# Weight loads issued without waiting for the four indirect gathers, in an attention and feed-forward kernel

## What was changed

The three waits of SyncE ahead of the loads of w1 and the fourth ahead of the rest of ff1 are gone, and with them the semaphores, the four memsets and their tile. The order of the loads in SyncE's queue is as before.

```diff
-    rest = sb("wait_carrier", [P, NV], FP32)
...
-    gx_issued, gc_issued = each("gx_issued"), each("gc_issued")
...
             load(0, 0)
             load(0, 1)
             sp.dma_start(w0[:], A["w0"]).then_inc(w0_in, 16)
-            sp.wait_ge(gx_issued[0], 1)
             load_w1(0)
-            sp.wait_ge(gx_issued[1], 1)
             load_w1(1)
             load(0, 2)
-            sp.wait_ge(gc_issued[0], 1)
             load_w1(2)
-            sp.wait_ge(gc_issued[1], 1)
             for j in range(3, len(LOADS)):
                 load(0, j)
...
                     in_offset=bass.IndirectOffsetOnAxis(ap=idx[:, t, :], axis=0)).then_inc(xn_in[t], 16)
-                nc.gpsimd.memset(rest[:, t:t + 1], 0.0).then_inc(gx_issued[t], 1)
...
                     in_offset=bass.IndirectOffsetOnAxis(ap=idx[:, OT + t, :], axis=0)).then_inc(cg_in[t], 16)
-                nc.gpsimd.memset(rest[:, OT + t:OT + t + 1], 0.0).then_inc(gc_issued[t], 1)
```

## The computation

```python
# x: (4, 512, 512), ctx_512: (4, 512, 128)
def gat_layer(x, adj, W, a_self, a_neigh, b):
    feat = einsum('nf,hfo->hno', x, W)
    e = leaky_relu(attn_self[:, :, None] + attn_neigh[:, None, :], 0.2)
    e = e + MASK_VAL * (1.0 - adj)[None, :, :]
    alpha = softmax(e, axis=-1)
    out = einsum('hnm,hmo->hno', alpha, feat) + b[:, None, :]
    return elu(concat_heads(out))

def _weight_quant(w):                       # needs the mean of |w| over all of w
    scale = 1.0 / clip(mean(abs(w)), 1e-05)
    return clip(round(w * scale), -1.0, 1.0) / scale

x = x + vmap(two gat_layers)(ctx_512, layernorm(x), W0, ..., W1, ...)
x = x + bitlinear(silu(bitlinear(layernorm(x), ffW1)), ffW2)   # 512 -> 2048 -> 512
```

## Where the time went without the edit

| | |
|---|---|
| time, median of 3 runs | 78.87 us (78.5 to 79.18) |
| profiled execution | 78.86 us, span of its slowest core 77.1 us (cores 73.4 to 77.1) |
| busy | PE 50.9 us, DVE 47.2, ACT 38.4, POOL 37.4 |
| DMA | 11.75 MB, 152 GB/s over the span |
| queue of the hardware loads | 10.75 MB; of the indirect gathers 0.66 MB |
| chain that ended last | PE 23%, DVE 22%, DMA 20%, POOL 18% |

### Profiler output for the unedited kernel

The page is one execution under the profiler, slowest core; times in us unless marked ns, Lnnn a source line. Parts: engine busy times, 40 slices in busy tenths (PEclk is TensorE's granted clock), DMA queues, the critical chain, the costliest instruction groups (busy, mean ns, idle before and its releaser), DMA issues.

```text
span 77.1 us, 766 instructions; the slowest of 8 cores (73.4 to 77.1 us)
## 1 busy us (share of the span) xinstructions
PE 50.9 (66%) x202; PEld 22.4 (29%) x202; DVE 47.2 (61%) x95; ACT 38.4 (50%) x66; POOL 37.4 (48%) x58
## 2 busy tenths in 40 slices
PE   0039799502929999999969843869992986890000
PEld 0023113001809241544424220325640632440000
DVE  2177236186005492659999799887999949764000
ACT  0923059193003830078899993499999494000000
POOL 4907800509780000000899993548869999420000
PEclk9999999996555555899999999999999999999755
DMA  0978999852499989999999500000000000003300
GB/s 15 264 134 199 308 351 328 259 149 70 70 283 287 342 298 370 230 327 336 304 311 358 204 4 0 9 0 0 0 0 0 0 0 0 0 0 147 125 17 0
DMA packets 4177, 11.75 MB, mean 152 GB/s; under 512 B 549, under 2 KB 553, under 8 KB 4170
## 3 DMA queue, kind: packets, MB, share of 16 engines
q1 hardware_dynamic: 3744, 10.75, 44.9%
q0 software_dynamic: 224, 0.66, 3.5%
q10 hardware_dynamic: 202, 0.27, 1.1%
HBM read 11.15 MB, written 0.52 MB: 152 GB/s over the span
## 4 chain that ended last, share of the span: by engine, by line
PE 23%; DVE 22%; DMA 20%; POOL 18%; issue 4%; ACT 3%; DVEq 0%; ACTq 0%; POOLq 0%
DMA x_neighbours<-in_x,idx 10%; POOL w1q L618 8%; PE bank L738 7%; DMA ctx_gathered<-in_ctx,idx 6%; PE bank_pair L774 5%; POOL w2q L618 5%; PE bank L795 4%; DMA x_own<-in_x 3%; DVE h_block_max L1088 3%; DVE w1q L1041 3%; POOL h_rounded L664 3%; PE bank_pair L729 3%; PE bank L718 3%; DVE place L995 2%; DVE w2q L1048 2%
## 5 line engine op out<-in xcount | busy, mean ns | idle before, releaser
L712 PE MATMUL bank<-clock_fill 128*128 128x512 bf16 x40 | 11.1, 422 | 0.0
L774 PE MATMUL bank_pair<-w1q,xqT 128*128 128x512 bf16 x32 | 7.7, 380 | 2.8 <-DVE w1q L1041 2.7
L738 PE MATMUL bank<-w,hT 128*128 128x512 f32 x16 | 9.4, 731 | 0.0
L618 POOL TENSOR_SCALAR w1q<-ff_raw,w_scale 128x1024 bf16<-128x1024 f32 x6 | 8.6, 1455 | 0.0
L1003 DVE TENSOR_REDUCE w_sums<-ff_raw 128x1 f32<-128x1024 f32 x6 | 7.2, 1211 | 2.0 <-DMA ff_raw<-in_ff 2.0
L795 PE MATMUL bank<-w2q,hqT 128*128 128x512 bf16 x32 | 7.5, 379 | 1.3 <-DVE w2q L1053 0.9
L612 POOL TENSOR_TENSOR x_rstd<-x_var_eps,neg_half 128x1 f32<-128x1 f32 x2 | 1.5, 758 | 13.8 <-DVE x_var_eps L1062 13.8
L889 ACT ACTIVATE w2q<-ff_raw 128x1024 bf16<-128x1024 f32 (+1 forms) x6 | 7.1, 1187 | 0.0
L715 PE MATMUL bank_pair<-chunk_select,b 4*128 4x512 f32 x4 | 3.7, 1089 | 5.0 <-DMA b<-in_b 5.0
L618 POOL TENSOR_SCALAR w2q<-ff_raw,w_scale 128x1024 bf16<-128x1024 f32 x5 | 6.8, 1368 | 0.4 <-DVE w_scale L1030 0.3
L922 ACT ACTIVATE hidden<-bank_pair,x_offset,x_dequant 128x1024 f32<-128x1024 f32 (+1 forms) x5 | 5.0, 1027 | 2.5 <-PE bank_pair L774 2.4
(11 more groups left out here) (118 smaller groups left out, 94.9 us busy)
## 6 DMA issues: line engine op xcount, KB each, us to landing
ff_raw<-in_ff SPq DMA_DIRECT2D x14, 512.0 KB, 10.0
ff_raw<-in_ff SPq DMA_DIRECT2D x4, 256.0 KB, 13.0
w<-in_w SPq DMA_DIRECT2D x3, 256.0 KB, 4.9
x_own<-in_x SPq DMA_DIRECT2D x2, 256.0 KB, 3.5
w<-in_w SPq DMA_DIRECT2D x1, 512.0 KB, 7.4
ctx<-in_ctx SPq DMA_DIRECT2D x1, 256.0 KB, 16.8
out<-result SPq DMA_DIRECT2D x1, 256.0 KB, 2.0
out<-result ACTq DMA_DIRECT2D x1, 256.0 KB, 2.1
```

Source lines behind the costliest of these rows:

```text
L618: nc.gpsimd.tensor_scalar(piece(wq, i, j), piece(raw, i, j), wscale[:, i:i + 1], ROUNDW, ALU.mult, ALU.add).then_inc(rounded[i]["pool"], 1)
L712: nc.tensor.matmul(unused[:], fill[:, 0:P], fill[:], start=True, stop=True)
L738: last = nc.tensor.matmul(ps_g[t][:], hT[:, t, c * P:(c + 1) * P], w1[:, c, :], start=False, stop=(c == KD - 1))
L774: last = nc.tensor.matmul(ps_1[f], xqT[:, t, kc, :], w1q[:, f, kc, :], start=(kc == 0), stop=(kc == KD - 1))
```

## On the chip

The kernel now needs 7.4% more time.

The kernel after took 84.84 us, median of 10 runs (83.93 to 86.32), beside 78.82 us before (10 runs): a ratio of 1.074, 95% interval 1.068 to 1.081. That is 6.0 us more. The forecast was 80.0 us. In some executions the cores of one die run at a lower clock and take longer; times in this document are medians of all runs, while ratios compare only runs without that, so a ratio need not be the quotient of two medians, and two of the traces (loads held back for the x gathers only, and at most four loads in flight) are of such executions.

A forecast was written before the change was run, and what follows sets the result against it. The prediction took the first 22 us as bound by a serial chain through the indirect gathers. Memset -0.3, second x gather +0.4 and ctx gather +1.0 gave +1.1 us, so 80.0 us, range 78.5 to 82.2.

The forecast's parts named there:

- Earlier weights buy nothing, as the chain holds no weight load.: First 22 us, a serial chain through the indirect gathers: no weight load on it, so earlier weights gain nothing.
- 0.28 us come off the chain with the memset between the x gathers.: GpSimd between the two x gathers (7.35 to 7.64): removing the memset and its pause saves about 0.28 us.
- The x gathers already ran against loads, so the second loses 0 to 1 us (0.4 in the sum).: x gathers, engines 1.01 and 0.89 busy from 7.6 to 15.5: second takes 0 to 1 us more, +0.4 in sum.
- A ctx gather grows by 1.0 us, by up to 3.35 us if the count of rows sets it.: ctx gathers, formerly at a nearly empty queue: up to 3.35 us more by rows, under 1 by bytes; 1.0 taken.
- The rest of the chain shifts with the second ctx gather.: After the second ctx_gathered gather, where TensorE goes on at 22.43 us: the rest follows and shifts with it.
- Sum +1.1 us, range 78.5 to 82.2.: Whole kernel: -0.3 + 0.4 + 1.0 = +1.1 us, so 80.0 us; slower by over 1% given 0.61.
- bytes in turns: x gathers under load: landed 3.35 us apart, taken as the time of 256 KB moved in turns with loads.

## Looking back

### Why the prediction was wrong

The main cause of the 6.0 us: with nothing held back, 2.6 to 4.0 MB of weight loads stood issued and unstarted when each indirect gather was issued, and about 1.1 MB of them moved before the gather's first packet did. That took 3.5 to 4.1 us, where a gather had waited 0.7 to 2.2 us before. Allowing only two loads in flight in the early part, with no load waiting for a gather, brought the wait down to 0.7 to 1.8 us and the time to 79.7 us, beside 84.5 us on the same chip for the kernel with all loads issued at once (memsets kept) and 79.0 us for the kernel before.

Full transfer engines alone do not explain it. During the wait of the first x gather they were 1.01 busy before and after, and 1.02 with four loads in flight; with 646, 2598 and 866 KB queued the wait was 1.47, 3.47 and 2.25 us. TensorE's clock does not explain it either, although TensorE paused for 9 to 11 us after: on the slowest core the granted clock fell to 0.50 (the 1.2 GHz level) during the idle time ahead of this work in both kernels, and from the transposition of tile 1 to the first output of the attention the slowest core took 11.6 us before (22.43 to 34.01) and 11.0 us after (28.83 to 39.86). The chain's rows of that output, before (L1014) and after (L1006):

```profile
34.01 0.70 DVE gat_out L1014
...
39.86 0.70 DVE gat_out L1006
```

Point by point:

- *Earlier weights buy nothing, as the chain holds no weight load.* Right. The loads now ran without a gap, and no step of the chain was earlier for it; TensorE's longest wait after was 10.6 us, for ctx_gathered on the slowest core. (The waits for ff_raw did not quite end by 10.4 us before: one of 0.19 us stands at 17.40. And from 18.5 to 20.5 us SyncE was no longer waiting, as the forecast had it, but issuing.)
- *0.28 us come off the chain with the memset between the x gathers.* It bought nothing: the chain now runs through the first x gather, and the memset stood behind that one. With the memsets put back and the waits left out the kernel was as slow (ratio 1.086, 1.069 to 1.104).
- *The x gathers already ran against loads, so the second loses 0 to 1 us (0.4 in the sum).* Wrong. The transfer engines were as busy before (1.01 from 7.6 to 12.1 us), but the share of busy time says nothing of how much stands in line. Before, 646 KB was queued at the first x gather, and 382 KB went ahead of it (1.47 us); after, 2598 KB was queued and 1094 KB went ahead (3.47 us). From the end of its issue to the semaphore of its landing it took 4.4 us before and 7.0 after, 2.6 more, and the first ctx gather's issue hangs on it; the second took 5.8 and 7.4, 1.6 more. With the loads held back for the ctx gathers only, this part alone cost 2.5 us.
- *A ctx gather grows by 1.0 us, by up to 3.35 us if the count of rows sets it.* This term of the sum was mis-sized, and for the wrong reason: neither bytes nor rows set it. From the end of its issue to the semaphore of its landing the second ctx gather took 2.6 us before and 6.6 after, 4.0 more, and the first 2.4 and 6.8, 4.4 more. Of the first one's 4.4 us the wait for the first packet is 2.9 (0.70 to 3.59), the drain behind it 0.4 (1.42 to 1.80), and the rest lies between its last packet and the semaphore. With the loads held back for the x gathers only, this part cost 4.6 us.
- *The rest of the chain shifts with the second ctx gather.* Incomplete: the forecast left out the work that had been hidden. Its semaphore came 5.6 us later, but that of the first one 7.0 us later, so TensorE's work on tile 0, hidden before behind the wait for the second gather, came onto the chain: the transposition of tile 1 starts 2.76 us behind that of tile 0 on the eight cores after, though its rows had landed. By medians of the cores it starts at 27.20 us, 20.62 before: +6.6 us, against +6.0 us in the time.
- *Sum +1.1 us, range 78.5 to 82.2.* The direction held; the size was a fifth of what was measured. The two halves cost 4.6 and 2.5 us by themselves, 7.1 together on their chip, beside 6.0 for the whole; the intervals (about 0.8 us either way for each) leave room for that difference, and the two need not add up.

The rows that could have told: on core 3 before, the first ctx gather met a nearly idle queue, and its rows were in use 3.2 us behind the end of its issue, while the first x gather needed 4.8 us with loads queued. The forecast put such differences down to bytes in turns instead of asking what stood ahead.

In the Trainium skill, "DMA: Bandwidth & Descriptors", section "Queues, rings and completion order", each transfer engine is said to take its queues in turn, a whole packet from one before it goes to the next, and a packet is put at typically 9 to 17 descriptors. By that rule a gather would wait for one packet of loads on each engine. Once a gather has begun, the trace is in keeping with turns: the 256 KB of an x gather drain in 2.5 to 3.3 us beside loads. For the beginning it depends on what is counted. The 1.1 MB that go first are 69 KB on each of 16 engines, about 17 of the profile's packets of up to 4 KB. If each of those is one descriptor, this is the upper end of one packet of that rule, and the trace agrees; if each is a packet of that rule, it is some 17 times too many. No run here tells the two apart, and the length of the wait is taken from the measurement.

What stays open: why the wait grows with the queue, and why it stops at about 3.5 us or 1.1 MB. That it is not the whole queue is seen in the kernel after (4.0 MB queued, 1.1 MB ahead). Nor is it simply all that is queued up to a bound: before, 382 of 646 KB went ahead of the first x gather, and with four loads in flight 650 to 830 KB of about 1.1 MB went ahead of the ctx gathers. No run here shows the mechanism. Nor was it tried whether loads in smaller pieces shorten the wait.

### What to carry to other kernels

A wait that holds bulk loads back until a small transfer on the critical path has been issued can be worth much more than it costs (6.0 us of 84.8 here), even when the transfer engines look equally busy with and without it: look at the bytes issued and not yet started at the moment when the urgent transfer is issued, not at the busy share. If the loads must start early, cap how many are in flight until the last urgent transfer is out, and no longer, and see that the cap does not delay a load that another engine needs in its order. And when a transfer of one tile is delayed, ask which work of that tile was hidden behind the wait for the next one.

### What the runs showed of the hardware

- In the kernel without the waits, where 2.6 to 4.0 MB of loads were queued, a gather waited 3.5 to 4.1 us for its first packet, whether it moved 64 KB or 256 KB; at an almost empty queue (54 to 206 KB) it waited 0.7 us.
- In between, the wait rose with the load bytes that moved ahead, for the first x gather: 0.73 us for 190 KB, 1.47 us for 382 KB, 2.25 us for 560 KB, 3.47 us for 1094 KB. The other gathers scatter around this: 1.97 us for 348 KB, 3.42 us for 648 KB.
- The engines were as busy (1.01) in a wait of 1.47 us as in one of 3.47 us.
- SyncE took 9.59 us to issue the last 15 loads of ff1 and ff2 before and 19.90 us after (slowest core of each). That the full queue held it up is inferred.
- Two x gathers issued 1.3 us apart into the full queue landed, by their semaphores, 1.7 us apart (14.64 and 16.35).
